# Scale of M from its squares, fillers between the first transposes, and single-column small operations on VectorE

### What is the reference?

```python
def block(x, ctx, Wq, bq, Wk, bk, Wv, bv, Wf):      # x (16, 512, 256), ctx (16, 64, 256)
    n = layernorm(x)
    q, k, v = n @ Wq.T + bq, n @ Wk.T + bk, n @ Wv.T + bv
    x = x + softmax(causal(q @ k.T / 16)) @ v
    n = layernorm(x)
    h = n @ ctx.T
    x = x + (gelu(h) * h) @ ctx
    xh = layernorm(x) @ hadamard(256)
    s = clip(max(abs(xh)), 1e-5) / 7                # per row
    xq = clip(round(xh / s), -8, 7) * s
    w = mean(abs(Wf), axis=1)                       # per output, clipped at 1e-5
    return x + xq @ (ternary(Wf / w) * w).T
```

### Which lines change?

The scale of M comes from the sum of the squares of M and of the bias, which ScalarE makes with an accumulated read, where it came from VectorE's largest absolute values; ScalarE then makes M's high part. VectorE normalises all four tiles of the first input, makes half of its high part and the low part of the value weights (this was GpSimd's, from a scaled copy of ScalarE's). TensorE runs more matmuls on zeros (`keep_warm`) around the sum for M and after each tile of the first transposes, and the sum for the ternary weights comes behind the first scores. Small operations of VectorE over two or four columns are written as operations of one column each, and some scalar_tensor_tensor forms become tensor_scalar. The Hadamard matrix of the first half gets a zero first column in place of the mean's correction. The quantiser's scale is split into a floor (from the standard deviation) and a step, whose reciprocal is the rounding scale; the output scale `qs` follows behind it. The load of the value weights no longer waits for the second half of the first input.

```diff
-        W_BANK, WF_BANK = bank(0, 3), bank(1, 3)
+        W_BANK, WF_BANK = bank(1, 0), bank(1, 3)
         M_PART = [bank(1, 1 + kc)[:, 0:C] for kc in range(KC)]
-        TOTAL = [bank(0, 2)[:, 0:1], bank(1, 0)[:, 0:1]]
+        TOTAL = [bank(0, 2)[:, 0:1], WF_BANK[:, 0:1]]
...
-            def value_weights_lo():
-
-                pool.wait_ge(wv_scaled_ready, 1)
-                nc.gpsimd.tensor_tensor(wv_lo[:], wv_scaled[:], wv_hi[:], ALU.subtract).then_inc(wv_ready, 1)
...
-            value_weights_lo()
-            input_rstd(1, slice(0, NT), 3)
+            input_rstd(1, slice(0, NH), 3)
+            input_rstd(1, slice(NH, NT), 4)
...
+            def bias_norm():
+
+                act.wait_ge(w_psum, 1)
+                nc.scalar.activation(bias_sq[:], W_BANK[:, 0:KC], ACT.Square, scale=V_DOWN, accum_out=redw[:, 0:1])\
+                    .then_inc(w_norm, 1)
+
+            def m_norms():
+
+                for kc in range(KC):
+                    act.wait_ge(m_psum, kc + 1)
+                    nc.scalar.activation(wv_sq[:, kc, :], M_PART[kc], ACT.Square, scale=V_DOWN,
+                                         accum_out=redm[:, kc:kc + 1]).then_inc(m_norm, 1)
+
+            def m_high():
+                act.wait_ge(m_scale_ready, 1)
+                for kc in range(KC):
+                    nc.scalar.activation(m_hi[:, kc, :], M_PART[kc], ACT.Copy, scale=wsc[0][:, 0:1])\
+                        .then_inc(m_hi_ready, 1)
...
-                nc.scalar.activation(wv_scaled[:], wvT_sb[:], ACT.Copy, scale=wsc[1][:, 0:1]).then_inc(wv_scaled_ready, 1)
...
-            normalise_input(0, (0, 1), 1)
+            m_norms()
+            bias_norm()
+            m_high()
             value_weights_norm()
-            input_hi(0)
+            input_hi(0, (0,))
             value_weights_hi()
             query_hi(0)
+            value_hi(0)
             weights_abs()
-            value_hi(0)
-            normalise_input(1, (0, 1, 2, 3), 2)
+            normalise_input(1, (0, 1), 1)
+            normalise_input(1, (2, 3), 2)
             exps(0, (0, 1))
-            input_hi(1)
+            input_hi(1, (0, 1))
...
-                nc.vector.tensor_scalar(var0[b][:, tiles], st0[b][:, tiles, 2], C * LN_EPS, None, ALU.add)\
-                    .then_inc(stats0_ready, 1)
+                for i in range(tiles.start, tiles.stop):
+                    ins = nc.vector.tensor_scalar(var0[b][:, i:i + 1], st0[b][:, i, 2:3], C * LN_EPS, None, ALU.add)
+                ins.then_inc(stats0_ready, 1)
...
-                nc.vector.scalar_tensor_tensor(shift1[u][:], mean_of(1, u), -1.0, rstd[1][u][:], ALU.mult, ALU.mult)\
-                    .then_inc(shift1_ready[u], 1)
+                for j in range(UNITS[u][2]):
+                    ins = nc.vector.tensor_scalar(shift1[u][:, j:j + 1], mean_of(1, u)[:, j:j + 1],
+                                                  rstd[1][u][:, j:j + 1], -1.0, ALU.mult, ALU.mult)
+                ins.then_inc(shift1_ready[u], 1)
...
-                    return nc.vector.tensor_scalar(var[k][u][:], st[k][u][:, :, 2], C * LN_EPS, None, ALU.add)
+                    nc.vector.tensor_scalar(var[k][u][:, 0:1], st[k][u][:, 0, 2:3], C * LN_EPS, None, ALU.add)
+                    return nc.vector.tensor_scalar(var[k][u][:, 1:2], st[k][u][:, 1, 2:3], C * LN_EPS, None, ALU.add)
...
-            def rows_of_m(kc):
-
-                dve.wait_ge(m_psum, kc + 1)
-                nc.vector.tensor_reduce(redm[:, kc:kc + 1], M_PART[kc], AX.X, ALU.max,
-                                        apply_absolute_value=True).then_inc(m_absmax, 1)
-
-            def largest_bias():
-
-                dve.wait_ge(w_psum, 1)
-                link(nc.vector.tensor_reduce(redw[:], W_BANK[:, 0:KC], AX.X, ALU.max, apply_absolute_value=True))
-                nc.vector.tensor_scalar(redw_min[:], redw[:], G_MIN, None, ALU.max).then_inc(w_absmax, 1)
-
             def m_scales():
 
                 dve.wait_ge(m_total, 1)
-                link(nc.vector.tensor_scalar(pw[0][:].bitcast(I32), TOTAL[0].bitcast(I32), EXPONENT, None,
-                                             ALU.bitwise_and))
-
-                link(nc.vector.tensor_scalar(wsc[0][:].bitcast(I32), pw[0][:].bitcast(I32), -1.0,
-                                             (254.0 + 7.0) * 2.0 ** 23, ALU.mult, ALU.add))
-
-            def m_high():
-                for kc in range(KC):
-                    nc.vector.tensor_scalar(m_hi[:, kc, :], M_PART[kc], wsc[0][:, 0:1], None, ALU.mult)\
-                        .then_inc(m_hi_ready, 1)
+                link(nc.vector.tensor_scalar(pw[0][:].bitcast(I32), TOTAL[0].bitcast(I32), 1, EXPONENT,
+                                             ALU.logical_shift_right, ALU.bitwise_and))
+
+                nc.vector.tensor_scalar(wsc[0][:].bitcast(I32), pw[0][:].bitcast(I32), -1.0, 189.0 * 2.0 ** 23,
+                                        ALU.mult, ALU.add).then_inc(m_scale_ready, 1)
+
+            def query_scales():
+
+                dve.wait_ge(m_scale_ready, 1)
                 nc.vector.tensor_scalar(q_bias[:], W_BANK[:, 0:KC], wsc[0][:, 0:1], X_SCALE, ALU.mult, ALU.mult)\
...
+            def input_hi(b, halves):
+                for kc in halves:
+                    dve.wait_ge(xT_psum, KC * b + kc + 1)
+                    nc.vector.tensor_scalar(xT_hi[b][:, kc, :], bank(b, kc)[:], XN_UP, None, ALU.mult)\
+                        .then_inc(xT_hi_ready[b][kc], 1)
+
+            def value_weights_lo():
+
+                dve.wait_ge(wv_hi_ready, 1)
+                nc.vector.scalar_tensor_tensor(wv_lo[:], wvT_sb[:], wsc[1][:, 0:1], wv_hi[:], ALU.mult, ALU.subtract)\
+                    .then_inc(wv_ready, 1)
...
-            def quant_scale(*units):
-
-
-
-                short = {u: root_of(u) / ROOT_C for u in units}
-                rows = {u: place_a(u).rearrange("p (i c) -> p i c", i=UNITS[u][2]) for u in units}
-                steps = []
-                for u in units:
-                    dve.wait_ge(had_psum, u + 1)
-                    dve.wait_ge(rstd_ready[2], u + 1)
-                    steps += [nc.vector.scalar_tensor_tensor(rows[u][:, :, 0], mean_of(2, u), -float(C), rows[u][:, :, 0],
-                                                             ALU.mult, ALU.add),
-                              nc.vector.tensor_scalar(rstd_q[u][:], rstd[2][u][:], short[u] / ACT_MAX, None, ALU.mult)]
-                link(*steps)
-                link(*[nc.vector.tensor_reduce(amax[u][:], rows[u], AX.X, ALU.max, apply_absolute_value=True)
-                       for u in units])
-                link(*[nc.vector.tensor_scalar(qs[u][:, j:j + 1], amax[u][:, j:j + 1], rstd_q[u][:, j:j + 1],
-                                               QUANT_MIN / ACT_MAX, ALU.mult, ALU.max)
-                       for u in units for j in range(UNITS[u][2])])
-                link(*[nc.vector.reciprocal(sinv[u][:], qs[u][:]) for u in units])
-                for u in units:
-                    nc.vector.scalar_tensor_tensor(qinv[u][:], sinv[u][:], short[u], rstd[2][u][:], ALU.mult, ALU.mult)\
-                        .then_inc(qinv_ready, 1)
+            def quant_floor(u):
+
+                short = root_of(u) / ROOT_C
+                dve.wait_ge(rstd_ready[2], u + 1)
+                link(nc.vector.reciprocal(std[u][:], rstd[2][u][:]))
+                link(*[nc.vector.tensor_scalar(floor[u][:, j:j + 1], std[u][:, j:j + 1], QUANT_MIN / (ACT_MAX * short),
+                                               None, ALU.mult) for j in range(UNITS[u][2])])
+
+            def quant_scale(u):
+
+                n = UNITS[u][2]
+                rows = place_a(u).rearrange("p (i c) -> p i c", i=n)
+                dve.wait_ge(had_psum, u + 1)
+                link(nc.vector.tensor_reduce(amax[u][:], rows, AX.X, ALU.max, apply_absolute_value=True))
+                link(*[nc.vector.tensor_scalar(step[u][:, j:j + 1], amax[u][:, j:j + 1], 1.0 / ACT_MAX,
+                                               floor[u][:, j:j + 1], ALU.mult, ALU.max) for j in range(n)])
+                nc.vector.reciprocal(qinv[u][:], step[u][:]).then_inc(qinv_ready, 1)
+                for j in range(n):
+                    ins = nc.vector.tensor_scalar(qs[u][:, j:j + 1], step[u][:, j:j + 1], rstd[2][u][:, j:j + 1],
+                                                  root_of(u) / ROOT_C, ALU.mult, ALU.mult)
+                ins.then_inc(qs_ready, 1)
...
-            rows_of_m(0)
-            input_shift(0, slice(0, NH), 1)
-            rows_of_m(1)
-            normalise_input(0, (2,), 2)
-            largest_bias()
-            normalise_input(0, (3,), 2)
             m_scales()
-            m_high()
+            normalise_input(0, (0, 1), 1)
+            normalise_input(0, (2, 3), 2)
+            query_scales()
+            input_hi(0, (1,))
+            wv_scales()
             m_low()
-            wv_scales()
             input_lo(0)
-            input_stats(1, 0)
```

(137 more changed lines are left out.)

9 lines of the change are left out of this document (1 added, 8 removed).

### Where does the old version spend its time?

How to read it: one execution, slowest core, us unless ns; L and a number is a source line. 1 busy time by engine, 2 the same in 40 slices (tenths; PEclk the granted TensorE clock), 3 DMA queues, 4 the chain that set the end, 5 groups by cost and what they waited for, 6 DMA issues and landing times.

```text
span 74.3 us, 1199 instructions; the slowest of 8 cores (71.6 to 74.3 us)
## 1 busy us (share of the span) xinstructions
PE 60.5 (81%) x395; PEld 43.2 (58%) x395; DVE 57.2 (77%) x162; ACT 40.7 (55%) x87; POOL 27.1 (36%) x36
## 2 busy tenths in 40 slices
PE   3999446999999979999999999989999956272520
PEld 1348345333887654889579888778986724240200
DVE  4000988991757998798897999998999999999860
ACT  3300056724769578637299995771296925855500
POOL 2000430069800000008700127939819293288600
PEclk9999997555999999999999999999999999995555
DMA  0866094680000000000000000000000002100342
GB/s 2 252 99 234 13 298 144 185 290 0 0 9 0 0 0 0 0 4 0 4 0 9 0 0 0 0 0 0 0 0 0 9 0 82 60 0 0 141 182 100
DMA packets 2389, 3.93 MB, mean 53 GB/s; under 512 B 272, under 2 KB 656, under 8 KB 2384
## 3 DMA queue, kind: packets, MB, share of 16 engines
q1 hardware_dynamic: 2240, 3.80, 16.0%
q10 hardware_dynamic: 144, 0.07, 0.4%
HBM read 2.82 MB, written 1.05 MB: 52 GB/s over the span
## 4 chain that ended last, share of the span: by engine, by line
PE 42%; DVE 33%; DMA 8%; ACT 7%; issue 5%; SPq 1%
PE bank L862 36%; DMA x<-in_x 8%; DVE st L545 5%; DVE amax L752 3%; DVE x L726 3%; DVE sums L735 2%; DVE gated_h L720 2%; PE bank L986 2%; DVE rstd_q L750 2%; DVE qinv L759 2%; ACT L450 2%; DVE qs L754 2%; PE bank L916 2%; DVE st L594 1%; ACT qT L469 1%
## 5 line engine op out<-in xcount | busy, mean ns | idle before, releaser
L304 POOL TENSOR_TENSOR rstd<-var,mhalf 128x2 f32<-128x2 f32 (+1 forms) x10 | 6.5, 655 | 25.6 <-DVE var L593 21.2
L545 DVE BATCH_NORM_STATS2 st<-x 128x6 f32<-128x512 f32 x10 | 6.9, 694 | 5.7 <-DMA x<-in_x 5.7
L388 ACT ACTIVATE xn<-x,shift,rstd 128x256 f32<-128x256 f32 x6 | 3.2, 590 | 7.1 <-DVE shift L573 7.1
L425 ACT ACTIVATE prob<-bank,ebias,exp_scale 128x128 f32<-128x128 f32 (+3 forms) x8 | 4.9, 622 | 1.7 <-DVE ebias L691 1.5
L463 ACT ACTIVATE rounded<-bank,rnd,qinv 128x256 f32<-128x256 f32 x8 | 4.2, 565 | 2.5 <-DVE qinv L759 2.5
L869 PE MATMUL bank<-warm 128*128 128x512 bf16 x11 | 4.5, 596 | 1.2 <-DVE warm L549 1.2
L862 PE MATMUL bank<-v_hi,pT_hi 128*128 128x256 f16 x20 | 5.5, 273 | 0.0
L862 PE MATMUL bank<-v_lo,pT_hi 128*128 128x256 f16 x20 | 5.5, 273 | 0.0
L862 PE MATMUL bank<-v_hi,pT_lo 128*128 128x256 f16 x20 | 5.5, 272 | 0.0
L862 PE MATMUL bank<-late_sb,uT 128*128 128x128 f32 x32 | 4.7, 284 | 0.9 <-ACT uT L455 0.9
L298 POOL TENSOR_TENSOR rstd<-var,mhalf 128x2 f32<-128x2 f32 (+1 forms) x3 | 2.4, 809 | 7.6 <-DVE var L561 7.5
(11 more groups left out here) (122 smaller groups left out, 173.6 us busy)
## 6 DMA issues: line engine op xcount, KB each, us to landing
x<-in_x SPq DMA_DIRECT2D x4, 256.0 KB, 5.3
out_y<-yout SPq DMA_DIRECT2D x3, 256.0 KB, 2.1
wk_sb<-in_wk SPq DMA_DIRECT2D x1, 256.0 KB, 3.4
wq_sb<-in_wq SPq DMA_DIRECT2D x1, 256.0 KB, 4.0
wvT_sb<-in_wvT SPq DMA_DIRECT2D x1, 256.0 KB, 3.7
late_sb<-in_late SPq DMA_DIRECT2D x1, 256.0 KB, 5.9
wfT_sb<-in_wffnT SPq DMA_DIRECT2D x1, 256.0 KB, 6.1
cT_sb<-in_ctxT SPq DMA_DIRECT2D x1, 256.0 KB, 6.5
```

The lines of the kernel that those rows point to most:

```text
L304: nc.gpsimd.tensor_tensor(rstd[k][u][:], var[k][u][:], mhalf[:, 0:UNITS[u][2]], ALU.pow)\
L388: nc.scalar.activation(xn0[b][:, i, :], xb[b][:, i, :], ACT.Identity, bias=shift0[b][:, i:i + 1], scale=rstd0[b][:, i:i + 1]).then_inc(xn0 ...
L425: nc.scalar.activation(prob[b][:, i, 0:w], score_bank(b, i)[:, 0:w], ACT.Exp, bias=ebias[b][:, i:i + 1], scale=exp_scale[:, 0:1], accum_ou ...
L545: return nc.vector.bn_stats(dst.rearrange("p i s -> p (i s)"), src[:, first:first + 2, :].rearrange("p i c -> p c i"))
```

### How fast was the old version?

| | |
|---|---|
| measured, median of three | 76.2 us (76.11 to 76.64) |
| the profiled execution's own time | 76.44 us |
| its span, slowest core (the eight: 71.6 to 74.3) | 74.3 us |
| TensorE matmul busy | 60.5 us, 81% |
| VectorE busy | 57.2 us, 77% |
| ScalarE busy | 40.7 us, 55% |
| GpSimd busy | 27.1 us, 36% |
| chain that ended last | PE 42%, DVE 33%, DMA 8%, ACT 7% |

### Did it help?

Run time went down by 4.4%.

The changed kernel takes 73.10 us (median of four, 72.38 to 74.58) where the kernel before takes 76.16 in the same comparison (median of four, 76.07 to 76.64): ratio 0.9559, 95% interval 0.9471 to 0.9646. The predicted 72.4 us, range 70.8 to 74.4, holds it.

A forecast was written before the change was run, and what follows sets the result against it. TensorE was taken to bound the first part from query's matmuls at 13.16 us, VectorE the end, 52 to 68 us; 76.2 less 1.8 (start) and 2.0 (end) gave 72.4 us, range 70.8 to 74.4.

The forecast's parts named there:

- both of its terms: Savings subtracted from 76.2 us: 1.8 us at the start on the slowest core, 2.0 us at the end.
- The end: Last stage, bounded by VectorE: blocked small operations go, about 2.2 us on the chain, counted as 2.0 us.
- three waits: VectorE's small operations lasting until GpSimd's ends: rstd_q 1.16 us, qinv 0.80, a var 0.67.
- The quantiser: At the end: scale one link shorter, about 0.2 us per last unit, mostly paid back by the floor's two linked steps.
- The start: First part, query matmuls on TensorE: fillers (matmuls on zeros) keep the full clock, saving 1.8 us on the slowest core.
- 2.5 us of matmuls: At the start: what the full clock, if it holds, saves in query's matmuls, before 0.5 us of waiting.
- the other side: Slower case, 77.2 us: transposes delayed, clock falls, query 1.5 us late, single columns blocked; slower by over 1% given 0.02.
- The wait of query for VectorE: At the start: query then waits about 0.5 us for M_lo and xT_lo on VectorE, taken off the clock's gain.

### Why was the prediction right in its time, with both of its terms off in size?

**The main cause.** VectorE's small operations no longer wait for GpSimd. That is all that a typical core gains: on one chip the median over cores and executions was 71.85 us before, 70.5 changed, and 71.9 again with the operations put back into one instruction over several columns and all the rest of the change kept, which took the kernel from 73.19 to 74.08 us. With nothing but the single-column operations put into the kernel before, the time from the addition of the first sequence's last attended tiles to the end (the end part) fell from 31.6 us to 29.5 to 30.2 us on every core. The second cause is TensorE's clock in the first products. It acts on late cores alone, but the slowest core is what is measured: between the two profiled executions the slowest core's span fell by 3.7 us, 2.5 of them ahead of that addition and 1.2 behind it. How much of the 3.1 us (76.16 to 73.10) each cause has therefore depends on how late the slowest core happens to be.

**The end, predicted at 2.0 us from waits of about 2.2.** The mechanism held. The sum had three waits (0.67, 1.16 and 0.80 us against 0.15 to 0.17 undisturbed); in the end part there are five of over half a microsecond on every core, with a shift at 0.54 and a second var at 0.65, so 3.8 us in all against 0.8 undisturbed, 3.0 us of waiting. Each ends with GpSimd's operation. Three of them on core 3 of the kernel before, and an rstd_q that didn't wait:

```profile
45.73 1.27 POOL L331 TENSOR_TENSOR ternT<-tern_p,tern_n 128x512 f16<-128x512 f32 x1
...
46.48 0.54 DVE L579 SCALAR_TENSOR_TENSOR shift<-st,rstd 128x2 f32<-128x2 f32 x1
...
51.47 1.43 POOL L320 TENSOR_TENSOR sums<-x 128x256 f32<-128x256 f32 x2
...
52.28 0.65 DVE L593 TENSOR_SCALAR var<-st 128x2 f32<-128x2 f32 x1
...
53.01 0.71 POOL L304 TENSOR_TENSOR rstd<-var,mhalf 128x2 f32<-128x2 f32 x1
...
53.24 0.15 DVE L750 TENSOR_SCALAR rstd_q<-rstd 128x2 f32<-128x2 f32 x1
...
55.56 1.41 POOL L320 TENSOR_TENSOR sums<-x 128x256 f32<-128x256 f32 x2 [1.85 <-DVE x L726]
...
56.33 0.67 DVE L593 TENSOR_SCALAR var<-st 128x2 f32<-128x2 f32 x1
```

Of the 3.0 us 1.2 to 2.1 came back. The step that was weak is that the added operations were put at nothing: on core 0 the single columns alone took VectorE's busy time over the end part from 27.6 to 25.8 us, with 95 instructions for 83, so that some 1.2 us of the 3.0 went into its other operations. Two waits left out and a cost left out nearly made up for each other: luck in the size, not in the mechanism.

Which forms wait is seen here: tensor_scalar over two columns of SBUF and scalar_tensor_tensor on two SBUF tensors, even of one column (qinv, 0.80); not the one-column tensor_scalar (0.20 for two beside GpSimd's 1.39), nor the reciprocal (0.15). The Trainium skill, "SBUF — State Buffer", section "SBUF: two separate sides", says that VectorE and GpSimd share a port pair as an exclusive lock, held for a whole instruction by a GpSimd operation or by a VectorE operation that runs in a 2-port mode or reads two SBUF inputs, whichever starts first. The trace agrees where GpSimd works on whole tiles: each waiting operation ends within 0.04 us of GpSimd's. It shows no such wait where GpSimd's own operation is small: beside rstd, of one or two columns and 0.55 to 0.71 us, the same two-column tensor_scalar took 0.15 to 0.17 us (the rows at 53.01 and 53.24). How long GpSimd holds the port in these isn't seen.

Waits ahead of the end part cost nothing that is seen. The kernel before has two more there, the shift of the second input (0.25 to 2.20 us by core) and an ebias (0.63). With the operations over several columns put back into the changed kernel they were 1.9 and 1.0 us, yet its cores reached the addition at 40.20 to 41.10 us, against 39.87 to 41.06 in single columns.

**The quantiser, predicted as paid back by its floor.** Right: the new quantiser on top of the single columns left the end at 29.7 to 30.3 us against 29.5 to 30.2.

**The start, predicted at 1.8 us on the slowest core.** That the added matmuls on zeros keep the clock held in both directions: with them alone in the kernel before, all eight cores showed 1.00 from 12.5 to 18.5 us where five had shown 0.50 to 0.87; with them taken out of the changed kernel, four of eight fell to 0.59 to 0.86. The size was off. The prediction's own terms, 2.5 us of matmuls less 0.5 of waiting, give 2.0, and it counted 1.8 without a reason for the rest. The 2.0 came: query's twelve matmuls ran from 13.16 to 18.24 us before and from 12.47 to 15.60 changed, 5.1 and 3.1 us. What it had put at nothing is that they also begin 0.7 us earlier (it had query wait until 13 us as before); together that is most of the 2.5 us that the slowest core gained. Two cores of the kernel before show the clock alone: one whose first transposes began at 10.29 us and that kept 1.00 reached the addition at 40.42 us, one that began them at 10.34 and fell to 0.50 at 42.74. Why one falls and another doesn't stays open: TensorE had been idle for 1.42 us ahead of these transposes on a core that kept 1.00, and for 1.36 on one that fell to 0.72.

Cores at full clock gained nothing: they reached the addition at 39.97 to 40.58 us before and at 39.87 to 41.06 changed. This is the larger fault of the term. The prediction subtracted one late core's saving from the time, where the metric takes the slowest of eight, whose lateness differs between executions and chips. On the chip named above, the median slowest core stood 1.55 us above the typical one before (73.4 against 71.85) and 0.9 us changed (71.4 against 70.5). Of the 2.0 us that the slowest core gained there, 1.35 are the typical core's and 0.65 lateness. The added matmuls on zeros alone brought 0.4% on a chip where late cores were rare. Where they are frequent the rest of the change is worth more: with the small operations over several columns again, thus without the main cause, the changed kernel was still at 0.976 of the kernel before. How that 2.4% divides between the matmuls on zeros and the rest of the new start wasn't run on that chip. On the other one the changed kernel without the matmuls on zeros took 73.70 us (72.17 to 74.78), and the kernel before with the single columns alone 73.65 (72.16 to 74.74), so no gain of the rest is seen in four executions each. Nor is the clock the only thing that makes a core late: the slowest execution of the changed kernel, 74.58 us, had one core at 72.8 us with a mean clock of 0.993, and no trace of it was kept.

**The sum.** That 72.4 us lies within 0.7 of the measured 73.10 is in part luck. On the slowest core of the profiled executions the start gave 0.7 us more than predicted and the end 0.8 less. The 77.2 us named for the other side follows from no stated terms: query late by 1.5 us alone would be 77.7. Of its conditions only VectorE's added work showed, and it did not make query late.

**The wait of query for VectorE, predicted at 0.5 us.** Right in size: four matmuls of 512 columns follow one another in 0.87 us at full clock (12.32 to 13.19 on core 0 of the kernel before), so twelve would take 2.6 us, and they took 3.1. What it left out is all that follows: on the chain of the changed kernel's slowest core VectorE stands from the input's high part to the value's low part, 11.93 to 19.64 us. Before, VectorE, ScalarE and GpSimd (the low part of the value weights) stood on the chain of a core at full clock until 16.20 us and TensorE from there; on the slowest core, at half clock, it was TensorE from 13.22 on. The chain of the changed kernel's slowest core, start, length, what:

```profile
11.93 0.69 DVE xT_hi L680
...
13.12 0.78 DVE m_lo L648 x2
13.90 1.20 DVE xT_lo L692 x2
15.10 0.66 DVE wv_lo L686
...
16.62 1.32 DVE q_lo L698 x2
...
19.04 0.61 DVE v_lo L704
19.64 0.14 issue
19.78 1.14 PE bank L895 x6
```

That may be why moving 1 us of weight sums behind the scores, which then begin at 18.2 us instead of 19.3 on a core at full clock, brought nothing by the end of the attention. It is read from the traces and wasn't isolated by a run.

### What carries over to other kernels?

Look in the trace for small VectorE operations that end together with a GpSimd operation over a whole tile: those on two SBUF tensors or over several columns cost 0.4 to 1 us each here, where a single-column tensor_scalar with a pointer scalar (its second operand read as one value per partition) costs 0.1 to 0.2, and two of those are cheaper than one that waits. Such a wait counts only where VectorE sets the pace: the longest of them here, 1.9 us while TensorE set the pace, cost nothing that is seen. A gain in one core's clock isn't a gain of the kernel: compare all cores, split each at one instruction, and see which part moved on all of them. Matmuls on zeros pay where cores fall to the half clock, and they cost little where TensorE would be idle: with them alone in the kernel before, cores reached the end of the attention at 39.80 us at the earliest, against 39.97.

### What did the runs show that had not been expected?

The clock at the end now shows in the time. In the kernel before, the time from the addition of the first sequence's last attended tiles to the end was 31.6 or 31.7 us at any clock of the cores (mean 0.84 to 0.94 over that part). In the changed kernel the two cores at 0.82 take 30.2 and 30.3 us and the six at 0.92 to 0.95 take 29.5 to 29.8; when it ran again, it was 30.2 and 30.3 at 0.82 and 0.84, and 29.6 to 30.0 at 0.92 to 0.98. The chain of the slowest core, the one that fell early, runs through TensorE and ScalarE there:

```profile
61.06 0.70 PE bank L1070 x2
61.78 0.39 ACT uT L468
...
62.31 2.05 PE bank L895 x8
64.36 0.23 PE bank L1092 x2
```

and that of core 1, still at full clock then, through VectorE:

```profile
61.25 0.35 DVE st L617
...
62.28 0.43 DVE amax L780
...
63.56 0.43 DVE amax L780
```

With VectorE's waits gone TensorE at the half clock became the limit of the end on two cores of eight, and about 0.5 us of the 1.9 us that the other cores' end gained is given back. That is read from the chains and not isolated by a run, and something else can cost as much: with the single columns alone in the kernel before, one core at a mean clock of 0.97 took 30.15 us.
